# Dividing the attention output in its transposed form, with on-chip transfers in place of transposes

**Profiler page.** How to read it: one execution, slowest core, us unless ns; L and a number is a source line. 1 busy time by engine, 2 the same in 40 slices (tenths; PEclk the granted TensorE clock), 3 DMA queues, 4 the chain that set the end, 5 groups by cost and what they waited for, 6 DMA issues and landing times.

```text
span 1751.4 us, 49490 instructions
## 1 busy us (share of the span) xinstructions
PE 1607.5 (92%) x21412; PEld 736.0 (42%) x21412; DVE 1250.0 (71%) x2768; ACT 1013.6 (58%) x1936; POOL 330.2 (19%) x625
## 2 busy tenths in 40 slices
PE   5699999999999999999999999999999952799997
PEld 2334344343434443444343434434443321466665
DVE  3298888888888888988888889898989317322211
ACT  3127777676777667766777677777767740122221
POOL 5002000220232014112201220032001010242432
PEclk8569999999999999999999999999999975799999
DMA  6940200020002002221210020002000022043531
GB/s 134 137 81 2 51 26 20 2 57 3 21 2 63 3 5 49 48 40 32 53 20 3 14 52 19 2 32 51 3 15 15 2 69 76 25 124 95 130 88 21
DMA packets 58898, 73.71 MB, mean 42 GB/s; under 512 B 8554, under 2 KB 51441, under 8 KB 58546
## 3 DMA queue, kind: packets, MB, share of 16 engines
q1 hardware_dynamic: 52536, 62.15, 15.4%
q0 software_dynamic: 6144, 8.39, 2.7%
HBM read 50.47 MB, written 19.66 MB: 40 GB/s over the span
## 4 chain that ended last, share of the span: by engine, by line
PE 82%; DVE 8%; ACT 3%; issue 3%; DMA 1%; POOL 1%; SPq 1%; POOLq 0%; DVEq 0%
PE ps L844 19%; PE ps L890 19%; PE ps L872 19%; PE ps L1102 6%; PE ps L1121 6%; PE ps L709 6%; DVE max_of_chunks L1408 5%; ACT probs_or_context L1206 3%; PE ps L729 1%; PE ps L750 1%; DMA query_stack<-max_rows 1%; PE ps L900 1%; SPq L427 1%; PE ps L907 1%; POOL x_normed L590 1%
## 5 line engine op out<-in xcount | busy, mean ns | idle before, releaser
L1408 DVE TENSOR_REDUCE max_of_chunks<-ps 128x1 f32<-128x401 f32 x2048 | 1047.5, 567 | 186.6 <-PE ps L844 172.3
L1206 ACT ACTIVATE probs_or_context<-ps 128x512 f32<-128x512 f32 (+1 forms) x1664 | 880.0, 597 | 369.3 <-PE ps L872 364.7
L844 PE MATMUL ps<-key_stack,query_stack 96*32 96x401 bf16 x8192 | 734.1, 344 | 24.7 <-issue 14.8
L872 PE MATMUL ps<-query_stack,key_stack 99*32 99x512 bf16 x6528 | 652.9, 382 | 15.1 <-ACT probs_or_context L1206 9.9
L890 PE MATMUL ps<-probs_or_context,values_and_ones 128*32 128x512 f32 (+1 forms) x3328 | 438.8, 599 | 0.9 <-ACT probs_or_context L1206 0.7
L844 PEld LDWEIGHTS ps<-key_stack,query_stack 96*32 96x32 bf16 x8192 | 227.4, 96 | 411.6 <-DVE max_of_chunks L1408 277.3
L872 PEld LDWEIGHTS ps<-query_stack,key_stack 99*32 99x32 bf16 x6528 | 186.0, 97 | 262.0 <-ACT probs_or_context L1206 102.6
L619 POOL TENSOR_TENSOR max_parts<-zero_column,max_work 128x16 bf16<-128x16 f32 x32 | 7.0, 218 | 861.0 <-DVE max_work L1414 861.0
L1102 PE MATMUL ps<-query_stack,key_stack 128*128 128x512 f32 x256 | 115.8, 607 | 0.7 <-ACT query_stack L1292 0.7
L1121 PE MATMUL ps<-key_stack 128*128 128x256 f32 x512 | 113.5, 380 | 0.0
L1297 ACT ACTIVATE key_stack<-ps,bias_columns 128x512 f32<-128x512 f32 x64 | 44.0, 687 | 119.0 <-PE ps L1102 119.0
(11 more groups left out here) (167 smaller groups left out, 797.5 us busy)
## 6 DMA issues: line engine op xcount, KB each, us to landing
key_stack<-in_L_ffn_W_dram SPq DMA_DIRECT2D x16, 1024.0 KB, 8.5
query_stack<-q_parts_scratch SPq DMA_DIRECT2D x48, 256.0 KB, 4.3
key_stack<-k_parts_scratch SPq DMA_DIRECT2D x48, 200.1 KB, 5.0
q_parts_scratch<-parts SPq DMA_DIRECT2D x24, 256.0 KB, 2.8
k_parts_scratch<-key_stack SPq DMA_DIRECT2D x2, 1200.8 KB, 11.2
k_parts_scratch<-parts SPq DMA_DIRECT2D x9, 256.0 KB, 3.0
out_dram<-x_resident SPq DMA_DIRECT2D x4, 512.0 KB, 3.1
normed_tokens_scratch<-x_normed SPq DMA_DIRECT2D x4, 512.0 KB, 4.2
```

The costliest lines, as they stand in the source:

```text
L844: ins = pe.matmul(ps[c0:c0 + COLS, bank, 0:MC], Qs[0:MAXROW, q0 + c0:q0 + c0 + COLS], ks[0:MAXROW, h, m0:m0 + MC], start=True, stop=True, ...
L872: ins = pe.matmul(ps[c0:c1, SCB + bank, :], ks[0:ROWS, h, kt * P + c0:kt * P + c1], Qs[0:ROWS, q0:q0 + 512], start=True, stop=True, tile_p ...
L1206: act.activation(probs[0:r, par, j, :], ps[0:r, SCB + bank_of(4 * kt + j)[0], :], ACT.Exp, scale=SCALE).then_inc(s_exp, 1)
L1408: dve.tensor_reduce(mpart[:, u % 2, n // 4, n % 4:n % 4 + 1], ps[:, bank_of(n)[0], 0:MC], AX.X, ALU.max).then_inc(s_mx, 1)
```

**Starting point.**

- median of 3 runs: 1749.67 us (1749.38 to 1750.71)
- profiled execution: time, span: 1753.15 us, 1751.4 us
- granted TensorE clock, mean: 0.947
- TensorE matmul busy: 1607.5 us, 92%
- VectorE busy: 1250.0 us, 71%
- ScalarE busy: 1013.6 us, 58%
- GpSimd busy: 330.2 us, 19%
- chain that ended last: TensorE 82%, VectorE 8%, ScalarE 3%, issue 3%
- maxima of the chunks, VectorE: 2048 instructions, 567 ns each, 1047.5 us
- copy of a finished unit, VectorE: 32 instructions, 681 ns each

**Task.**

```python
def attention(query, key, value, Wq, bq, Wk, bk, Wv, bv, Wo, bo):
    q = (query @ Wq + bq).reshape(B, Nq, 16, 16).transpose(0, 2, 1, 3)
    k = (key @ Wk + bk).reshape(B, Nk, 16, 16).transpose(0, 2, 1, 3)
    v = (value @ Wv + bv).reshape(B, Nk, 16, 16).transpose(0, 2, 1, 3)
    attn = jnp.einsum('bhqd,bhkd->bhqk', q, k) * SCALE
    attn = jax.nn.softmax(attn, axis=-1)
    out = jnp.einsum('bhqk,bhkd->bhqd', attn, v)
    return out.transpose(0, 2, 1, 3).reshape(B, Nq, 256) @ Wo + bo

x = x + attention(layernorm(x), ctx, ctx, ...)   # layer 0, then its experts
x = x + attention(layernorm(x), ctx, ctx, ...)   # layer 1, then its experts
```

**Patch.** The four transposes of a finished unit, the transposes back, and ScalarE's copy of them are gone. SyncE issues eight transfers for each unit instead: four move the 16 value rows of a head to their place in the transposed output, and four spread the head's denominator row over 16 partitions. After each second unit VectorE takes the reciprocal of the 128x512 denominators in place and multiplies the 128x512 output in place. The projection and what follows it in a unit with g = 0 stand one or two tiles earlier.

```diff
-        otok = sb("attn_tokens", [P, 4, C])
+        oden = sb("denominators", [P, 512])
         oT = sb("attn_normed_T", [P, NC, 512])
-        rden = sb("denominators", [P, 4, 4])
...
+            def move_attn(u):
+
+                vb, g = u // G, u % G
+                sp.wait_ge(s_osb, u + 1)
+                if g == 0 and vb > 0:
+                    sp.wait_ge(s_pj, 2 * vb)
+                if g % 2 == 0 and u > 0:
+                    sp.wait_ge(s_on, u // 2)
+                p0 = g % 2 * 64
+                for j in range(4):
+                    rows_ = slice(p0 + HD * j, p0 + HD * (j + 1))
+                    sp.dma_start(oT[rows_, g // 2, :], osb[32 * j:32 * j + HD, :]).then_inc(s_omove, 16)
+                    sp.dma_start(oden[rows_, :], osb[32 * j + HD:32 * j + HD + 1, :].unsqueeze(1).broadcast_to([1, HD, 512])).then_inc(s_omove, 16)
...
             for u in range(NU):
                 vb, g = u // G, u % G
+                if u > 0:
+                    move_attn(u - 1)
                 if g == 2 and vb + 1 < NB:
                     stack_q(vb + 1)
...
             sp.wait_ge(s_sc, 4 * KT * NU)
+            move_attn(NU - 1)
...
-            def turn_attn():
-                take_misc()
-                pe.wait_ge(s_osb, osbT_seen.next())
-                for t in range(4):
-                    ins = pe.transpose(ps[:, MISC, t * P:(t + 1) * P], osb[:, t * P:(t + 1) * P], ident[:, :])
-                ins.then_inc(s_oTmm, 1)
-                leave_misc(s_on, norm_seen)
-
-            def turn_back(c):
-                take_misc()
-                for t in range(4):
-                    ins = pe.transpose(ps[:, MISC, t * P:(t + 1) * P], otok[:, t, c * P:(c + 1) * P], ident[:, :])
-                ins.then_inc(s_o2, 1)
-                leave_misc(s_oT, oTc_seen)
-
             def project_out(vb, i):
                 take_misc()
+                pe.wait_ge(s_on, 2 * vb)
...
-                    if kt == 1 and u > 0:
-                        turn_attn()
                     if g == 0 and vb > 0:
-                        if kt in (4, 5):
-                            turn_back(kt - 4)
-                        if kt in (6, 8):
-                            project_out(vb, (kt - 6) // 2)
+                        if kt in (5, 7):
+                            project_out(vb, (kt - 5) // 2)
...
             weigh(NU - 1, KT - 1)
-            turn_attn()
-            turn_back(0)
-            turn_back(1)
             project_out(NB, 0)
...
-            def copy_attn_T(c):
-                act.wait_ge(s_o2, o2.next())
-                act.activation(oT[:, c, :], ps[:, MISC, :], ACT.Copy).then_inc(s_oT, 1)
...
-            def copy_attn():
+            def copy_attn(u):
                 dve.wait_ge(s_pv, pv_seen.next(KT))
+                if u > 0:
+                    dve.wait_ge(s_omove, 128 * u)
                 dve.tensor_copy(osb[:, :], ps[:, PVB, :]).then_inc(s_osb, 1)
 
-            def divide(g):
-                dve.wait_ge(s_oTmm, oTmm.next())
-                turned = ps[:, MISC, :].rearrange("p (t j d) -> p t j d", t=4, j=4)
-                link(dve.reciprocal(rden[:, :, :], turned[:, :, :, HD]))
-                dve.tensor_tensor(otok[:, :, g * 4 * HD:(g + 1) * 4 * HD].rearrange("p t (j d) -> p t j d", j=4),
-                                  turned[:, :, :, 0:HD], rden[:, :, :].unsqueeze(3).broadcast_to([P, 4, 4, HD]),
-                                  ALU.mult).then_inc(s_on, 1)
+            def divide(u):
+
+                dve.wait_ge(s_omove, 128 * (u + 1))
+                c = u % G // 2
+                link(dve.reciprocal(oden[:, :], oden[:, :]))
+                dve.tensor_tensor(oT[:, c, :], oT[:, c, :], oden[:, :], ALU.mult).then_inc(s_on, 1)
...
-                            if kt == 2 and u > 0:
-                                divide((g - 1) % G)
-                            if g == 0 and vb > 0 and kt in (7, 9):
-                                add_attn(vb - 1, (kt - 7) // 2)
+                            if kt == 3 and g % 2 == 0 and u > 0:
+                                divide(u - 1)
+                            if g == 0 and vb > 0 and kt in (6, 8):
+                                add_attn(vb - 1, (kt - 6) // 2)
```

More of the change, by code:

```diff
@@ L300, in build_two_layers @@
         s_osb = sem("attn_T_copied")
-        s_oTmm = sem("attn_transposed")
+        s_omove = sem("attn_rows_moved")
         s_on = sem("attn_divided")
-        s_o2 = sem("attn_transposed_back")
-        s_oT = sem("attn_normed_T_copied")
         s_pj = sem("attn_projected")
@@ L731, in value_tile @@
                 ins.then_inc(s_vmm, 1)
-            norm_seen, jt_seen, xa_seen, oTc_seen, xT_seen, v_seen, lg_seen, kept_seen, y_seen = (Count() for _ in range(9))
+            jt_seen, xa_seen, xT_seen, v_seen, lg_seen, kept_seen, y_seen = (Count() for _ in range(7))
             v_seen.next(KT)
@@ L892, in weigh @@
                 ins.then_inc(s_pv, 1)
-            osbT_seen = Count()
-            def turn_attn():
-                take_misc()
-                pe.wait_ge(s_osb, osbT_seen.next())
-                for t in range(4):
-                    ins = pe.transpose(ps[:, MISC, t * P:(t + 1) * P], osb[:, t * P:(t + 1) * P], ident[:, :])
-                ins.then_inc(s_oTmm, 1)
-                leave_misc(s_on, norm_seen)
-            def turn_back(c):
-                take_misc()
-                for t in range(4):
-                    ins = pe.transpose(ps[:, MISC, t * P:(t + 1) * P], otok[:, t, c * P:(c + 1) * P], ident[:, :])
-                ins.then_inc(s_o2, 1)
-                leave_misc(s_oT, oTc_seen)
             def project_out(vb, i):
                 take_misc()
+                pe.wait_ge(s_on, 2 * vb)
                 if vb == QB + 1 and i == 0:
@@ L1206, in probabilities @@
                 act.activation(probs[0:r, par, j, :], ps[0:r, SCB + bank_of(4 * kt + j)[0], :], ACT.Exp, scale=SCALE).then_inc(s_exp, 1)
-            o2 = Count()
-            def copy_attn_T(c):
-                act.wait_ge(s_o2, o2.next())
-                act.activation(oT[:, c, :], ps[:, MISC, :], ACT.Copy).then_inc(s_oT, 1)
             def unit(u):
@@ L1220, in unit @@
                         probabilities(kt, j, par)
-                    if g == 0 and vb > 0 and kt in (5, 6):
-                        copy_attn_T(kt - 5)
                     if g == 1 and vb + 1 < NB:
@@ L1280, in _ @@
                 unit(u)
-            copy_attn_T(0)
-            copy_attn_T(1)
             act.wait_ge(s_sg, QB - 1)
@@ L1416, in _ @@
             pv_seen = Count()
-            oTmm = Count()
-            def copy_attn():
+            def copy_attn(u):
                 dve.wait_ge(s_pv, pv_seen.next(KT))
+                if u > 0:
+                    dve.wait_ge(s_omove, 128 * u)
                 dve.tensor_copy(osb[:, :], ps[:, PVB, :]).then_inc(s_osb, 1)
-            def divide(g):
-                dve.wait_ge(s_oTmm, oTmm.next())
-                turned = ps[:, MISC, :].rearrange("p (t j d) -> p t j d", t=4, j=4)
-                link(dve.reciprocal(rden[:, :, :], turned[:, :, :, HD]))
-                dve.tensor_tensor(otok[:, :, g * 4 * HD:(g + 1) * 4 * HD].rearrange("p t (j d) -> p t j d", j=4),
-                                  turned[:, :, :, 0:HD], rden[:, :, :].unsqueeze(3).broadcast_to([P, 4, 4, HD]),
-                                  ALU.mult).then_inc(s_on, 1)
+            def divide(u):
[3 more added lines that the diff above has]
+                dve.tensor_tensor(oT[:, c, :], oT[:, c, :], oden[:, :], ALU.mult).then_inc(s_on, 1)
             pj = Count()
@@ L1452, in unit @@
                             if kt == 0 and u > 0:
-                                copy_attn()
+                                copy_attn(u - 1)
                         if place == 4:
-                            if kt == 2 and u > 0:
-                                divide((g - 1) % G)
-                            if g == 0 and vb > 0 and kt in (7, 9):
-                                add_attn(vb - 1, (kt - 7) // 2)
-                            if g == 0 and vb + 1 < NB and kt in (8, 10, 11):
-                                if kt == 8 and vb == 0:
+                            if kt == 3 and g % 2 == 0 and u > 0:
+                                divide(u - 1)
+                            if g == 0 and vb > 0 and kt in (6, 8):
+                                add_attn(vb - 1, (kt - 6) // 2)
+                            if g == 0 and vb + 1 < NB and kt in (7, 9, 10):
+                                if kt == 7 and vb == 0:
                                     dve.wait_ge(s_xrest, 16)
-                                if kt == 8 and vb + 1 >= QB:
+                                if kt == 7 and vb + 1 >= QB:
                                     dve.wait_ge(s_x2, vb + 2 - QB)
-                                if kt < 11:
-                                    stats("q", vb + 1, kt - 8, kt - 6)
+                                if kt < 10:
```

(5 more changed lines are left out.)

**Predicted.** TensorE was taken to set the pace of the attention units, with VectorE close behind. From 1749.7 us: minus 28 (transposes), plus 30 (divisions), 18 (query stack) and 3 (end) gave 1773 us, range 1748 to 1798.

**Effect.** Change in run time: +2.8%.

The changed kernel takes 1799.72 us (median of 4 runs, 1796.96 to 1800.55) against 1749.53 us for the kernel before (4 runs): a ratio of 1.0283, 95% interval 1.0265 to 1.0301. It is slower by 50 us. The forecast was 1773 us, 1748 to 1798.

A forecast was written before the change was run, and what follows sets the result against it.

The forecast's parts named there:

- The removed transposes: Attention units on TensorE: 48 groups of four transposes go, 0.59 us each, saving 28 us in all.
- The reciprocal's length: VectorE's reciprocal of a 128x512 tile: estimated 3.0 us, at 5 to 6 ns an element over a fixed 157 ns.
- The cost of a division: Reciprocal and product on VectorE, some 3.65 us in one piece: TensorE waits 2.0 us on each of 15, 30 us.
- a lead of 1.5 us: VectorE can lag TensorE by two to four chunks of maxima, about 1.5 us, before TensorE waits.
- The late query stack: Moves ahead of the next query stack on SyncE's queue delay it: 2.5 us in each of 7 blocks, 18 us.
- The end of attention: After the last unit: three transposing steps go, a transfer and a long reciprocal come, 3 us more.
- The strongest way to the other side: Reciprocal hides in VectorE's idle time, stack comes in time: 1725 us; chance of faster 0.13.

**Why the prediction was wrong.**

The direction was right, and the time lay above the range, 1799.7 us for a forecast of 1773 with 1798 as the upper end. The main cause of the measured slowdown is the division in place: a 128x512 reciprocal holds VectorE for 3.35 us, and the product for 0.69 us more, while TensorE waits for the banks that VectorE should empty, and afterwards TensorE runs on a lower clock. Two pairs of runs show it: 15 such reciprocals added alone to the kernel before made it 60.7 us slower (1807.8 against 1747.0 us), and taking them out of the changed kernel, where the query stack did not come late, made it 79.2 us faster (1726.1 against 1805.4 us; the four runs of the slower one lay between 1790 and 1812, and the nearest two runs of the pair are 62 us apart).

**The removed transposes, forecast at 28 us: right.** In the kernel with neither reciprocals nor a late query stack, TensorE was busy 1192.0 us in the attention stretch against 1221.2 us before, 29.2 us less, and the stretch was 30.0 us shorter. The saving is real and on the path.

**The reciprocal's length, estimated at 3.0 us: short by a tenth.** It took 3.35 us. From 16 to 512 elements the rows give (3345 - 248) / 496 = 6.2 ns an element, where 5 to 6 had been read from forms of 4 and 16; those two rows taken at their word, (248 - 178) / 12 = 5.8 ns, would have given 3.1 us. The Trainium skill, "VectorE: DVE Perf Modes", section "First, the fixed hardware budget", says that the reciprocal is an iterative divide with a repeat count of 8. Together with that page's clock of 0.96 GHz that would be an estimate of 8.3 ns an element and 4.3 us; the measured 6.2 ns and 3.35 us decide, and agree only in that the cost is several times that of a product of the same size (0.69 us).

**The cost of a division, forecast at 2.0 us each and 30 us in all: this is the step that failed.** The price was the length of the block less a lead of 1.5 us that TensorE was thought to have, and nothing for what follows. The block was 4.04 us instead of 3.65. In units with g = 2 (the third of a block's four) the usual wait was 2.5 us, a lead of 1.5 us as assumed; in those with g = 0 (the first of four) it was 3.2 us, a lead of 0.9. The 15 waits add up to 47.7 us, of which 6.2 belong to one division whose own transfers came late. TensorE's idle time in the attention stretch rose by 44.6 us, from 35.0 to 79.6, with 4.7 us of it for the query stack. The larger miss is the clock, for which the step had no term. The granted clock was 1.00 (2.4 GHz) up to a 3.16 us wait, 0.50 (1.2 GHz) in the 5.4 us behind it, and then went back to 1.00. The same 18944 instructions kept TensorE busy 1218.3 us in the changed kernel and 1192.0 us in the one without reciprocals and with an early stack: 26 us. The Trainium skill, "TensorE: Matmul & The Clock Gate", section "HAM oscillation — how this bites in real kernels", tells how waits inside a loop make the matmuls behind each of them start at half rate; the trace agrees for 13 of the 15 waits, with 0.55 us for four chunks instead of 0.35 behind the wait of 3.16 us, but behind one of 2.50 us the clock stayed at 1.00 for 12 us. Cutting the same reciprocals in four, a tile apart, brought the time from 1799.7 to 1783.4 us with VectorE's work slightly higher, so the length of the blockage counts, and not only the sum of work. It does not explain all: 17 us over the kernel without reciprocals (1766.4) stayed.

**The late query stack, forecast at 18 us on top: real, but not additive.** The moves do hold up the stack, and with the reciprocals left out TensorE waited 28.4 us for it in 7 places, 4.1 us each, more than the 2.5 us forecast. Each issue took 0.63 us on the queue, where 0.45 had been read from three that took 1.77 us (0.59 each). In the changed kernel only 4.7 us of these waits showed, because in the same unit the division's wait of 2.5 us and the slow clock behind it had already delayed TensorE by about as much as the stack was late. With both costs the kernel took 1799.7 us, without the reciprocal 1766.4, with an early stack only 1805.4, with neither cost 1726.1: the first cure alone wins 33 us, the second nothing that the runs resolve, and both together 74 (30 and 73 by the ratios to the kernel before). The lengths of the units show where. In the seven that hold a division and load a stack (g = 2) the four kernels took 303.9, 311.9, 304.0 and 272.1 us, so either cost alone fills the time; in the seven with a division and no stack (g = 0) they took 326.5, 289.6, 326.6 and 290.9 us.

**The end of attention, forecast at 3 us: 6.1 us.** The last unit's eight issues, their landing and a 3.35 us reciprocal stand alone there, and TensorE waits 12.3 us for them; without the reciprocal it waited 8.9.

**The sum for the attention stretch:** -29.2 for the transposes, +26.4 for the clock and +44.6 for idle time (41.8 by the rounded terms) give +41.7 us, the difference between the profiles. This is a splitting of that difference and no independent proof of it; with 6.1 at the end and 0.6 less at the start the spans differ by 47.2 us. The forecast was also nearer than its mechanism deserved: without the 18 us for the stack, of which only 4.7 us of waits showed, it would have been 1755 us, 45 us too low. The strongest way to the other side was sketched at 1725 us, for a hidden reciprocal and a stack in time. The run with no reciprocal and an early stack took 1726.1 us, but it leaves the reciprocal out and does not compute the attention, so no run here found a division that costs nothing.

**What to carry to other kernels.**

Where two engines pass tiles through a few banks, price an added instruction by its length against the lead that the banks allow, not by its share of the engine's idle time, and look at the other engine's clock behind the wait. A per-element cost that looks harmless on 16 elements has to be multiplied out before an operation is widened to 512, and a long operation is better cut into pieces between the hand-overs (here that won 16 of the 33 us that leaving it out won). When two delays fall in the same unit, add neither their costs nor the gains of their cures: take one away and see which wait stands there instead.

**What the runs showed of the hardware that was not expected.**

- Waits of 2.1 to 2.7 us on TensorE cost most of their length again behind them. Fifteen added reciprocals gave 35.1 us of idle time and 25.3 us of slower matmuls, 1.7 us for each on average. It is uneven: in the 12 us behind a wait the mean granted clock was under 1.00 for 10 of the 14 waits over 2 us there, and for 13 of the 15 in the changed kernel, and it was whole behind the others. The changed kernel with an early query stack ran from 1789.9 to 1811.6 us as its mean granted clock went from 0.936 to 0.923.
- A reciprocal on VectorE takes 6.2 ns an element of each partition in f32 (3345 ns for 512, 944 ns for 128), where a product of two tiles takes 692 ns for 512.
- A transfer within the chip that spreads one row of 2 KB over 16 partitions lands as soon as one that moves 16 rows: 2.5 and 2.3 us. The issues hold up what stands behind them, about 0.63 us from one to the next on SyncE's queue, and 5 us for the eight of a unit.
